# The order of 64 neighbour rankings in a fused graph and attention kernel: full pace to the sixteenth tile, then a constant lead

### What is the reference?

```python
x = x + gnn(adj, layernorm(x), W, b)          # x: 8 x 1024 x 128, adj: 8 x 1024 x 1024
x = x + ffn(layernorm(x), ...)

def gnn(A, X, W, b):
    scores = where(A != 0, -arange(N), -inf)
    vals, idx = top_k(scores, 25)              # the first 25 neighbours of each row
    agg = where(vals > -inf, X[idx], -inf).max(over the 25)
    agg = where(degree <= 25, maximum(agg, 0), agg)
    return relu(concat(X, agg) @ W + b)

def ffn(x, ...):                               # 4 heads of width 32, 4 query experts each
    sx = x @ hl_w + hl_b                       # per head
    att = softmax(causal(q @ k.T * sqrt(32)))  # per head and expert, 1024 x 1024
    out = att @ v
    ...                                        # expert gate, layernorm, two small matmuls, head gate
```

### Which lines change?

It changes the model's times of the rankings, and of the adjacency loads that are placed by them. Before, the first three tiles stood 10.6 us apart, those up to the sixteenth 13.5, and the other 48 were spread evenly to the model's time 1958. After, all stand 10.6 apart until this would run more than fifteen tiles ahead of the gathers (tile 20), and from there each stands at a fixed place behind the end of the gather fifteen tiles back, 31.3 apart; the last begins at the model's 1567.

```diff
-    AHEAD = IDX - 1
-    rank_time = [8 + 10.6 * min(g, 2) + 13.5 * max(0, min(g, AHEAD) - 2) for g in range(TILES)]
-    for g in range(AHEAD + 1, TILES):
-        rank_time[g] = rank_time[AHEAD] + (gathered(TILES - 3) - 8 - rank_time[AHEAD]) * (g - AHEAD) / (TILES - 1 - AHEAD)
+    rank_time = [max(8 + 10.6 * g, gathered(g - IDX + 1) + 8) for g in range(TILES)]
     at(46, "setup", 0)
     for g in range(TILES):
-        step = 1.15 if g < 3 else 1.4 if g < AHEAD else 3.2
+        step = 1.15 if rank_time[g] == 8 + 10.6 * g else 3.2
         at(max(0.0, rank_time[g - 2] + 1.3) if g >= 2 else 0.1 * g, "adj_load", g)
         for s in range(RANK):
             at(rank_time[g] + step * s, "rank", g, s)
```

### What did one profiled run look like?

How to read it: one execution, slowest core, us unless ns; L and a number is a source line. 1 busy time by engine, 2 the same in 40 slices (tenths; PEclk the granted TensorE clock), 3 DMA queues, 4 the chain that set the end, 5 groups by cost and what they waited for, 6 DMA issues and landing times.

```text
span 2681.9 us, 33854 instructions
## 1 busy us (share of the span) xinstructions
PE 2006.7 (75%) x10791; PEld 1018.4 (38%) x10860; DVE 1872.2 (70%) x2739; ACT 1688.0 (63%) x3928; POOL 1636.3 (61%) x1632
## 2 busy tenths in 40 slices
PE   0027667775888788878888788787888888888885
PEld 0014334342444344434444444344444444444442
DVE  8868687667677677857677587867777687745542
ACT  0016456664776667756676678666777677777872
POOL 7777777777777677675655657765766666600000
PEclk9986668785888789878887789888888798899996
DMA  4467564656665556555554556656655556532210
GB/s 111 88 128 155 110 132 86 131 118 146 124 140 122 122 123 136 133 113 116 126 127 96 122 124 140 124 123 125 130 117 136 112 122 126 99 93 62 70 35 20
DMA packets 203208, 305.80 MB, mean 114 GB/s; under 512 B 44596, under 2 KB 103416, under 8 KB 203032
## 3 DMA queue, kind: packets, MB, share of 16 engines
q0 software_dynamic: 51200, 104.96, 27.3%
q1 hardware_dynamic: 151832, 198.68, 26.2%
HBM read 239.48 MB, written 62.95 MB: 113 GB/s over the span
## 4 chain that ended last, share of the span: by engine, by line
PE 36%; DVE 24%; ACT 13%; issue 11%; POOL 10%; DMA 5%; SPq 1%; another core or an unknown queue 0%; ACTq 0%; DVEq 0%; POOLq 0%
POOL fetched L554 10%; DVE mx L1066 8%; PE PVO L874 7%; PE MX L831 6%; ACT MX L665 6%; PE G L858 5%; DVE fetched L1024 4%; PE PVO L771 3%; ACT probs L654 3%; DVE top L1012 3%; DVE score L1014 3%; PE G L816 2%; DMA k_st<-sx_cols 2%; PE MX L838 1%; DMA q_cols<-q_hl 1%
## 5 line engine op out<-in xcount | busy, mean ns | idle before, releaser
L554 POOL DMA_INDIRECT fetched<-table,index x1600 | 1623.4, 1015 | 704.1 <-issue 479.1
L1066 DVE TENSOR_REDUCE mx<-MX 128x1 fp32r<-128x896 f32 (+6 forms) x704 | 721.4, 1026 | 458.0 <-PE MX L838 430.4
L654 ACT ACTIVATE probs<-G 128x512 f32<-128x512 f32 (+1 forms) x1216 | 682.1, 578 | 416.2 <-PE G L861 220.4
L665 ACT ACTIVATE MX<-MX,mx 128x128 f32<-128x128 f32 (+7 forms) x1024 | 736.5, 724 | 227.9 <-DVE mx L1066 225.3
L831 PE MATMUL MX<-k_st,q_st 96*128 96x512 f32 (+3 forms) x1536 | 546.4, 444 | 195.7 <-ACT MX L665 165.8
L858 PE MATMUL G<-q_st,k_st 97*128 97x512 f32 (+3 forms) x1536 | 621.6, 453 | 91.8 <-ACT probs L654 17.2
L771 PE MATMUL PVO<-still 128*128 128x256 bf16 x1440 | 433.3, 301 | 25.9 <-DMA k_st<-sx_cols 23.9
L874 PE MATMUL PVO<-probs,v_sb 128*32 128x512 f32 (+3 forms) x3072 | 387.5, 581 | 30.0 <-ACT probs L654 22.5
L831 PEld LDWEIGHTS MX<-k_st,q_st 96*128 96x128 f32 x1536 | 287.2, 225 | 291.3 <-ACT MX L665 230.5
L858 PEld LDWEIGHTS G<-q_st,k_st 97*128 97x128 f32 x1536 | 299.4, 214 | 156.0 <-ACT probs L654 30.3
L771 PEld LDWEIGHTS PVO<-still 128*128 128x128 bf16 x1440 | 150.8, 105 | 430.0 <-issue 391.1
(11 more groups left out here) (150 smaller groups left out, 1520.1 us busy)
## 6 DMA issues: line engine op xcount, KB each, us to landing
q_st<-q_cols SPq DMA_DIRECT2D x192, 256.0 KB
adj_t<-in_adj SPq DMA_DIRECT2D x64, 512.0 KB
q_cols<-q_hl SPq DMA_DIRECT2D x64, 512.0 KB
fetched<-table,index POOLq DMA_INDIRECT x1600
rep<-sx_cols SPq DMA_DIRECT2D x256, 64.0 KB
k_st<-sx_cols SPq DMA_DIRECT2D x192, 64.0 KB
sx_cols<-sx_hl SPq DMA_DIRECT2D x16, 512.0 KB, 4.1
xa<-in_x SPq DMA_DIRECT2D x8, 512.0 KB, 6.2
```

What stands on the lines that cost most here:

```text
L554: pool.indirect_dma_start(fetched[k % 2][:, r, :], None, table[k // T][:, :], bass.IndirectOffsetOnAxis(ap=index[:, k % IDX, r:r + 1], axi ...
L654: act.activation(probs[k % NP][:, 0:ne * w], gbank("score", k)[:, 0:ne * w], ACT.Exp)\
L665: last = act.activation(MX[k % 2][:, base:base + n_cols], MX[k % 2][:, base:base + n_cols], ACT.Exp, bias=mx[j % 2][:, e, t:t + 1].bitcast ...
L1066: dve.tensor_reduce(mx[j % 2][:, e0:e0 + ne, t], src, AX.X, ALU.max, negate=True).then_inc(mx_dve, 1)
```

### How fast was the old version?

| | |
|---|---|
| time, median of 3 | 2683.26 us (2670.07 to 2686.22) |
| profiled execution, its time and its span | 2683.74 us, 2681.9 us |
| busy: PE, DVE, ACT, POOL | 2006.7 (75%), 1872.2 (70%), 1688.0 (63%), 1636.3 (61%) us |
| gathers (POOL L554) | 1600, 1015 ns each, first at 19.6 us, last at 2340.7 us |
| what the gathers waited for, beside their own issue | the reduction `agg` L1032 134.3 us, the stored table 61.1 us, the index step 29.6 us |
| 1600 to 1800 us | PE 166.85, DVE 150.66 us busy, 139 POOL instructions |
| 1800 to 2000 us | PE 165.76, DVE 150.48 us busy, 134 POOL instructions |
| 2000 to 2200 us | PE 164.97, DVE 145.08 us busy, 133 POOL instructions |

### Did it help?

Run time went down by 1.1%.

The changed kernel takes 2652.93 us (median of 9 runs, 2642.52 to 2657.27) beside 2682.92 us (median of 9, 2669.97 to 2689.95) for the kernel before: a ratio of 0.9892, 95% interval 0.987 to 0.9914. That is 30 us, 1.1% less; the interval is 0.9 to 1.3% less. The profiled execution took 2652.93 us with a span of 2651.1. By the diff the full pace runs to tile 20; the title's sixteenth tile is where the old order changed its pace.

The account below looks back on a forecast made before the run. VectorE, nearly full at the start, and later attention, which the gathers follow, were taken as bounds. The terms -35 + 19 + 15 gave -1 us, so no change: likeliest 2680 us, range 2640 to 2720.

Parts of the forecast that it names:

- no change as the likeliest case: Whole kernel: the sum of -1 us was forecast as no change, with chance 0.52 for within 1%.
- The last stretch, 35 us less: Last 391 us of the schedule: it loses 10.7 rankings at 3.3 us a tile, about 35 us less.
- The middle, 19 us more: Middle of the kernel: some 5.7 of the rankings taken from the end go there, 19 us more.
- The start, 15 us of delay: Start: five rankings add 50 us of VectorE where at most 42 are free; 15 us delay to first attention jobs.
- The case that was named for the slower side: Crowded start delays reductions; some 40 us carried through every gather to the end, 2725 us; slower by over 1%: 0.23.

### Why the time fell, and which terms of the forecast were wrong

A lag or a gain here is how much later or earlier than in the kernel before the last step of the reduction of a tile's fetched rows starts in the trace. The start is up to tile 6, the middle tiles 6 to 48, the last stretch tiles 48 to 63.

**The main cause.** The last ranking now begins at 1835 us instead of 2281, and with VectorE free of rankings the last fifteen gathers and the attention beside them run faster: in the last stretch the kernel gains 46 us. With eleven rankings whose results nothing reads put back into that stretch, and nothing else, the kernel took 2692.03 us instead of 2652.93 and gained 12 us there instead of 46. All five kernels whose needed rankings end this early and that have none put back gained 39 to 46 us in this stretch, whatever else differed in them; the three others with rankings to the end (old order ending 40 us earlier, full-pace start with the old end, dummy rankings) gained 8 to 12. Counted from tile 49 instead of 48 the two groups gained 33 to 39 and 5 to 8 us. The 46 us, 5 us in the middle and a loss of 23 at the start make the 28 us by which the last tile is earlier.

**The forecast as a whole.** It gave 2680 us with a range of 2640 to 2720, and no change as the likeliest case. The time, 2652.93, is in the range, 27 below its middle; the change was 1.1% (0.9 to 1.3), at the edge of the 1% that was called no change. Three terms made the sum: 35 us less for the rankings taken out of the last stretch, 19 more for those moved to the middle, 15 more for those moved to the start. Against the trace they are off by 11, 24 and 8 us, the last the other way; that the sum came this near is in part luck.

- *The last stretch, 35 us less.* The price holds: the eleven rankings put back cost 39 us by the time and 34 by the trace, 3.1 to 3.5 us for each, where the forecast took 3.3. It had that price from the rankings' share of the chain over the whole kernel, and that a mean over stretches with different limits fits this one is luck, as the next term shows. The other 12 of the 46 us were gained with rankings there as well, and what gives these was not separated.
- *The middle, 19 us more.* This is the step that failed. The same 3.3 us were charged for the rankings moved there, and measured was a gain of 5 (the lag went from 23 us at tile 6 to 18 at tile 48). The price is not a constant per ranking: with the same pace of one per gather, but every ranking 15.6 us earlier within the gather's period of 31.3 in the schedule, the middle lost 38 us and the kernel took 2713.08 us. With the old start and the rankings spread evenly, 28.4 us apart in the schedule and so sliding against the gathers, the middle lost 38 us too. The same old start with the constant lead behind it lost nothing there from tile 9 on (a lag of 20 us at tile 9, 15 at tile 48), with 48 rankings between 240 and 1840 us against 47 in the evenly spread order. The constant lead puts each ranking into a place where it costs attention nothing here.
- *The start, 15 us of delay.* Too small by 8: 23 us at tile 6. VectorE was full from 60 to 180 us, as the 42 free us against 50 of added work had said. That the pace of the first sixteen is to blame does not hold: with the old pace kept until the lead was reached, the lag at tile 9 was 20 us all the same and the time 2650.23.

**The case that was named for the slower side**, some 40 us of start delay carried to the end through the reductions, began as described: gathers waited 27.4 us for the reduction in the first 400 us, against 0.3 before. The delay was 23 us instead of 40, was carried to tile 48, and was then more than paid back. With full pace at the start and the old end it did come about: a lag of 27.5 us at the last tile and 2705.02 us.

**A cause that the profile offered and that was not the main one.** Before the change a gather near the end waited 14.1 us for its own index list, 17.3 us in that stretch with one other. With the old order ended 40 us earlier these waits fell to 4.1 us and the last stretch gained 10 us, but the middle lost 9 and the kernel took 2685.1 us, as before. And with the eleven dummy rankings there was no such wait at all and most of the gain was gone. Here the removal of a wait that the profile names did not reach the end.

**What stays open.** Why the place within the period costs so much. It is not the ranking steps that lie between the first and the last step of a reduction: 2 us later none lay there, the reduction took 8.6 us instead of 9.5, and the time stayed at 2655.76. In the slow placement, 15.6 us earlier, the chain ran through no gather at all (0% against 7%) and MAX8 with MATCH_REPLACE8 had 10% of it (against 7%), so the steps stood in front of something that attention waited for. ScalarE's wait for VectorE's row maxima, 168.3 us against 145.4 between 400 and 1850 us, points to these, but no run moved them alone. TensorE's granted clock was lower there too, 0.81 against 0.84 between 400 and 1840 us; whether as cause or effect is not known. The Trainium skill, page "Perfetto Trace Analysis", section "Tensor Engine Instruction (MATMUL, LD_WEIGHTS)", says in a note that VectorE's queue is strictly first in, first out. These runs agree in so far as an order alone, with no instruction added, moved the time by 60 us.

### What carries over to other kernels?

Read a stretch's price from that stretch: a ranking of some 10 us on a shared engine cost 3.5 us near the end (39 us for eleven dummy rankings), nothing in the middle at one place in the period and a good deal at another. Work that can be done ahead is best finished before the stretch where its engine sets the pace. In a periodic pipeline a fixed place within the period can be free, as here, or cost as much as a pace that slides against it (38 us in the middle for each), so try a placement shifted by half a period before trusting either.

### What did the runs show of the hardware?

TensorE's mean granted clock over 1840 to 2340 us was 0.86 before the change, 0.92 after, and 0.88 with the dummy rankings put back (1.0 is the 2.4 GHz level; such means lie between the two levels). It does not go by the rankings alone: over all nine kernels it was 0.89 to 0.92 in the five with at most one ranking there and 0.86 to 0.89 in the four with ten or eleven. TensorE was busy 421.07, 429.85 and 420.47 us of these 500 in the first three. So some of the 46 us may be the clock's; how much was not separated.
